# Attention: the second transposes of the probabilities moved ahead of the next unit's first G products

### What is the reference?

```python
def mha(xq, ctx, wq, wk, wv, wo, bo):        # 32 sequences of 64 tokens, 16 heads of 64
    q = (xq @ wq).reshape(b, sq, H, DH).transpose(0, 2, 1, 3)
    k = (ctx @ wk).reshape(b, sk, H, DH).transpose(0, 2, 1, 3)
    v = (ctx @ wv).reshape(b, sk, H, DH).transpose(0, 2, 1, 3)
    scores = jnp.einsum('bhqd,bhkd->bhqk', q, k) / math.sqrt(DH)
    attn = jax.nn.softmax(scores, axis=-1)
    out = jnp.einsum('bhqk,bhkd->bhqd', attn, v)
    return out.transpose(0, 2, 1, 3).reshape(b, sq, INNER) @ wo + bo
```

### What was edited?

On ScalarE, VectorE and TensorE alike, the second half of the transposes (PT_high, PT_low and PT with 1) goes directly behind the first, ahead of the first two G of the next unit. ScalarE and VectorE change as TensorE does:

```diff
 # scalar engine
                 if n >= 1:
                     PT_high(n - 1, 0)
+                    PT_high(n - 1, 1)
                 if n + 1 < ITEMS:
                     G_high(n + 1, 0)
                     G_high(n + 1, 1)
-                if n >= 1:
-                    PT_high(n - 1, 1)
                 if 0 <= n < ITEMS:
                     exps(n, 0)
 # vector engine
                 if n >= 1:
                     PT_low(n - 1, 0)
+                    PT_low(n - 1, 1)
                 if n + 1 < ITEMS:
                     G_low(n + 1, 0)
                     G_low(n + 1, 1)
-                if n >= 1:
-                    PT_low(n - 1, 1)
                 if 0 <= n < ITEMS:
                     sums(n, 0)
 # tensor engine
                 if n >= 1:
                     PT(n - 1, 0)
+                    PT(n - 1, 1)
                 if n + 1 < ITEMS:
                     G(n + 1, 0)
                     G(n + 1, 1)
-                if n >= 1:
-                    PT(n - 1, 1)
                 if 0 <= n < ITEMS:
                     less_max(n, 0)
```

### What did one profiled run look like?

How to read it: one execution, slowest core, us unless ns; L and a number is a source line. 1 busy time by engine, 2 the same in 40 slices (tenths; PEclk the granted TensorE clock), 3 DMA queues, 4 the chain that set the end, 5 groups by cost and what they waited for, 6 DMA issues and landing times. The chain is left out here.

```text
span 1024.3 us, 32088 instructions
## 1 busy us (share of the span) xinstructions
PE 908.9 (89%) x13472; PEld 717.0 (70%) x13472; DVE 739.2 (72%) x1834; ACT 479.2 (47%) x899; POOL 565.5 (55%) x516
## 2 busy tenths in 40 slices
PE   3478668999999999999998997999999999998886
PEld 3356556777878787778776875778777777777554
DVE  5666675776867677676769665877878778787665
ACT  2134322423232322323232225778787787877752
POOL 3588831334343433434354555767676876767673
PEclk9555555999999999999999998999999999999998
DMA  9212007342223232222233320000000000000001
GB/s 252 40 40 67 3 1 158 94 113 70 80 52 82 67 83 66 63 84 65 84 86 99 110 83 1 3 4 3 3 3 4 3 3 4 3 3 3 3 1 42
DMA packets 46532, 51.81 MB, mean 51 GB/s; under 512 B 22165, under 2 KB 37302, under 8 KB 46390
## 3 DMA queue, kind: packets, MB, share of 16 engines
q1 hardware_dynamic: 43472, 48.78, 18.4%
q10 hardware_dynamic: 2918, 1.01, 0.6%
HBM read 48.20 MB, written 1.57 MB: 49 GB/s over the span
## 5 line engine op out<-in xcount | busy, mean ns | idle before, releaser
L760 POOL TENSOR_TENSOR ex<-ex,xn 128x512 f32<-128x512 f32 x128 | 163.8, 1280 | 247.5 <-ACT thcb L1013 160.4
L1013 ACT ACTIVATE thcb<-ps 128x512 f32<-128x512 f32 x132 | 78.9, 598 | 204.6 <-PE ps L1873 198.7
L846 POOL TENSOR_TENSOR wu<-encC,wu 128x1024 f16<-128x1024 f32 x64 | 135.6, 2134 | 26.2 <-ACT encC L1091 26.1
L1888 PE MATMUL ps<-ex,wd 128*128 128x256 f32 x512 | 140.3, 396 | 1.3 <-POOL ex L760 0.9
L1439 DVE SCALAR_TENSOR_TENSOR ex<-thcb,ps 128x512 f32<-128x512 f32 x132 | 90.6, 686 | 49.3 <-ACT thcb L1013 44.5
L1873 PE MATMUL ps<-xnT,wg 128*128 128x256 f16 x768 | 106.5, 275 | 1.5 <-DVE ex L1445 1.4
L840 POOL TENSOR_TENSOR wd<-wd,a_sum 128x512 f32<-128x512 f32 x64 | 66.6, 1042 | 72.9 <-DVE a_sum L1570 72.7
L1873 PE MATMUL ps<-xnT,wu 128*128 128x256 f16 x768 | 106.1, 275 | 0.0
L1942 PE MATMUL ps<-wg,M 128*128 128x128 f16 x1536 | 97.4, 221 | 2.0 <-DVE wg L1539 2.0
L1942 PEld LDWEIGHTS ps<-wg,M 128*128 128x128 f16 x1536 | 92.3, 99 | 6.8 <-DVE wg L1539 2.4
L1813 PEld LDWEIGHTS ps<-eb,encC 128*128 128x128 f16 x3072 | 86.7, 98 | 14.1 <-DVE eb L1305 7.3
(11 more groups left out here) (335 smaller groups left out, 1767.4 us busy)
## 6 DMA issues: line engine op xcount, KB each, us to landing
xn<-coef_rows SPq DMA_DIRECT2D x128, 256.0 KB, 4.0
thcb<-in_L_ffn_Wg SPq DMA_DIRECT2D x8, 256.0 KB, 3.7
thcb<-in_L_ffn_Wu SPq DMA_DIRECT2D x8, 256.0 KB, 3.6
wd<-in_L_ffn_Wd SPq DMA_DIRECT2D x2, 1024.0 KB, 10.3
xtok<-in_x SPq DMA_DIRECT2D x4, 256.0 KB, 6.5
thcb<-in_ctx SPq DMA_DIRECT2D x2, 512.0 KB, 11.4
wu<-in_L_xcond_attn_wq SPq DMA_DIRECT2D x2, 512.0 KB, 11.0
wu<-in_L_xcond_attn_wk SPq DMA_DIRECT2D x2, 512.0 KB, 10.7
```

Source lines behind the costliest of these rows:

```text
L760: nc.gpsimd.tensor_tensor(hid[:, side(m, n), :], gu[:, side(m, n), :], other, ALU.mult)\
L846: nc.gpsimd.tensor_tensor(z[:, 1, 8 * u:8 * u + 8, :], a_Zc[:, u], z[:, 0, 8 * u:8 * u + 8, :], ALU.subtract)\
L1013: nc.scalar.activation(th[:, side(m, n), :], bank(side(m, n)), ACT.Tanh, scale=0.5 / WSCALE)\
L1888: last = mm(bank(5)[:, half * HT:(half + 1) * HT], wd[:, 2 * q + p, :], hid[:, side(m, n), p * HT:(p + 1) * HT], start=(n == 0 and p == 0) ...
```

### What were the times without the change?

| | before |
|---|---|
| median of three runs | 1026.65 us |
| the profiled execution | 1026.17 us |
| its span | 1024.3 us |
| TensorE busy (PE) | 908.9 us, 89% |
| VectorE busy (DVE) | 739.2 us, 72% |
| GpSimd busy (POOL) | 565.5 us, 55% |
| ScalarE busy (ACT) | 479.2 us, 47% |

### Did it help?

| | before | after |
|---|---|---|
| median | 1026.54 us (20 runs) | 1024.53 us (20 runs, 1022.88 to 1028.08) |
| the profiled execution | 1026.17 us | 1025.07 us |
| its span | 1024.3 us | 1023.1 us |

A forecast was written before the change was run, and what follows sets the result against it. TensorE was taken to have the least slack in the attentions, with VectorE's chain taking back most of the wait saved before O. 1026.6 less 5.1 (3.1 plus 2.0) gave about 1021.5 us; predicted 1021.3, between 1015.5 and 1026.9.

The forecast's parts named there:

- a sum of 5.1 us saved: Whole kernel: 3.1 us kept by the fourth units plus 2.0 us from units not fully chained, taken off 1026.6 us.
- That step of the forecast: Attention stage: TensorE has least slack; its regular hole before O, 22 waits, 10.3 us in 300 us, would close.
- the bound of 11 us: TensorE's hole in front of O, scaled from 29 units to 31, is worth at most 11 us; less than half expected.
- VectorE's chain would take nearly all of the saving back: First and second units: back transposes wait for the gather, normalised rows' transposes for VectorE, so they gain next to nothing.
- The fourth turns' term: Fourth units keep their saving in front of O: eight at 0.51 us, less two, make 3.1 us.
- the exception: Two of the eight fourth units also wait for a gather, so their 0.51 us each is not counted.
- a quarter of the remaining 8 us, for units that are not fully chained, adds 2.0: Of the 8 us left after the fourth units' 3.1, a quarter stays saved where VectorE's chain is not continuous: 2.0 us.
- The feared other side: ScalarE's G copies start one transpose copy later, VectorE stands 0.3 us in sixteen first and second units: 1031 us; slower by over 0.5%: 0.06.

### Why was the prediction right in direction and too large in size?

The forecast was 1021.3 us, between 1015.5 and 1026.9, from a sum of 5.1 us saved, which gives 1021.5; measured were 2.0 us by the medians and 2.8 by the ratio (1024.53 us, 0.27% less). The time lies inside the range. A gain of over 0.5% had been given a chance of 0.48 and one within 0.5%, which came, 0.46.

**What the change did.** TensorE's idle time in front of O, 10.3 us in 22 waits between 640 and 940 us, is gone, and TensorE was the engine that set the time there (busy 76.31 of 80 us in the stretch from 700 to 780 us before the change). That step of the forecast held, as did the bound of 11 us that was put on it.

**Where it went, turn by turn.** A turn is one pass of the loop, four make a stage, and O of one unit is made in each. The forecast said that in the first and second turns VectorE's chain would take nearly all of the saving back, and that the fourth keeps it. The table has start of O to start of O, from unit 21 to unit 25, in us. The column names the turn in which the interval ends, so the second holds the first turn's transposes back, and the third holds the second turn's transposes of the normalised rows:

| kernel | fourth | first | second | third | sum |
|---|---|---|---|---|---|
| before | 10.20 | 10.19 | 10.84 | 10.64 | 41.87 |
| changed | 9.62 | 9.62 | 10.91 | 11.13 | 41.28 |
| new order in third and fourth turns only | 9.62 | 10.20 | 10.84 | 10.62 | 41.28 |
| new order in first and second turns only | 10.20 | 9.62 | 10.90 | 11.14 | 41.86 |
| changed, gather earlier | 9.62 | 9.62 | 10.12 | 11.13 | 40.49 |
| changed, normalised rows' transposes behind Z | 9.62 | 9.62 | 10.91 | 10.06 | 40.21 |

The main cause of the small result is that VectorE's chain takes most of the saving back at the next place where TensorE needs it. O starts 0.36 to 0.58 us sooner after the maxima in three turns of four. In the first turn the transposes back then wait for the gather, VectorE's copy of O out of PSUM: its chain from the first low half of PT to the gather's end takes 5.52 us in either order, and from O to the transposes back it is 3.61 us where it was 3.03. In the second the transposes of the normalised rows wait for VectorE, 7.0 us in seven turns where they waited 3.2. Only the fourth turn's 0.58 us stays. The experiments bear this out. From O of unit 0 to O of unit 28 it took 294.86 us before, 291.21 with the whole change, 291.23 with the new order in third and fourth turns only, and 294.67 with it in first and second turns only. Both waits can be removed: with VectorE's gather 0.9 us earlier the 28 turns took 285.68 us, 5.5 less, and with six Z products moved into the wait of the second turn 283.14 us, 8.1 less. So the savings were turned into waits, and were not the price of moving the G copies back by one transpose copy. Not all of the 5.5 and 8.1 us is returned saving: the gather's move brought 1.35 us without the change too, and 3.2 of the 7.0 us of the second turns' waiting were there before.

**The fourth turns' term.** Eight fourth turns at 0.51 us, less two that also wait for a gather, made 3.1 us. Two fourth turns also hold transposes of a later stage's rows (x2), which wait for the gather. Measured over whole stages (the pieces at both ends of the 28 turns taken as one), those without x2 transposes gained 0.58 to 0.59 us each and the two with them 0.36, together the 3.65 us of the 28 turns. The eighth fourth turn, in the last stage, has no G left to go ahead of, and its interval was 9.01 us before and is 9.00 after. So the exception was right in kind (TensorE waits 1.3 us in all for the gather in front of the x2 transposes), and that six turns at 0.51 us came near the sum of five at 0.58 and two at 0.36 is in part luck.

**The step that failed** is "a quarter of the remaining 8 us, for units that are not fully chained, adds 2.0". First and second turns gave next to nothing: with the new order in them alone the 28 turns took 294.67 us instead of 294.86, 0.19 less. The term had no row behind it. Without it the forecast's 5.1 us would have been 3.1, near the 3.65 us that the 28 turns gave.

**What was left out** is what stands behind the attentions. At the last stage's second turn, the first feed-forward norm depends on a long chain through VectorE and GpSimd. There TensorE arrives earlier and waits 2.10 us instead of 1.60. In the profiled execution its granted clock then averaged 0.64 over 4.80 us, and six Z products (2.64 us instead of 1.46) and S (2.07 instead of 1.56) ran long. The two together cost 2.14 of the 4.04 us that the kernel was ahead. That TensorE's clock follows how busy the engine has been recently is what the Trainium skill says too (TensorE: Matmul & The Clock Gate, What's actually happening). By that rule the slow products belong to the wait ahead of them, and the trace agrees as far as it goes: the granted clock was 1.00 until 939.25 us, with TensorE busy 2.98 of the 5.07 us before it. But two other kernels had the same stretch ahead, 2.98 us busy of 5.07 and of 5.08 with a wait of 2.10 us in it, and full-speed products behind it, so the length of the wait does not decide it alone. With Z put into that wait, the turn takes 11.05 us instead of 13.99, and the kernel 1022.18 us instead of 1024.53, though the intervals of these two overlap and 1.03 us were lost again two turns on.

Some more is lost in the feed-forward: at O of the last unit the changed kernel is 1.89 us ahead, at the start of the last product group 0.72 (1017.86 us instead of 1018.58). In both kernels the clock falls once more around a wait of 2.96 and 2.95 us for the last gather, on other products in each. Before:

```profile
975.78 0.66 PE L1931 MATMUL ps<-ident,wd 128*128 128x128 f32 x4 [2.96 <-DVE wd L1577]
976.27 1.97 PE L2037 MATMUL ps<-xT,w1h 128*128 128x512 f16 x6
...
978.28 0.75 DVE L1626 SCALAR_TENSOR_TENSOR ex<-ps,b1c,ex 128x512 f32<-128x512 f32 x1 [2.56 <-PE ps L2037]
```

And after:

```profile
973.88 1.07 PE L1929 MATMUL ps<-ident,wd 128*128 128x128 f32 x4 [2.95 <-DVE wd L1576]
974.75 2.76 PE L2035 MATMUL ps<-xT,w1h 128*128 128x512 f16 x6
...
977.55 0.75 DVE L1625 SCALAR_TENSOR_TENSOR ex<-ps,b1c,ex 128x512 f32<-128x512 f32 x1 [3.72 <-PE ps L2035]
```

Before, it falls in the course of the first f_up group (the feed-forward's first products, L2037), afterwards already at the transposes. From the start of these transposes to VectorE's operation on the products it takes 2.50 us before, 3.67 after, and 2.12 with the new order in third and fourth turns only, where these products run at full speed. The 1.17 us between the first two are the loss. This is read from the traces and was not tried.

**The feared other side** was that VectorE would stand 0.3 us for the G copies in sixteen turns, for 1031 us. It did not: VectorE's G low halves follow the transposes' low halves without a gap, and its chain from these to the gather takes 5.52 us in a first turn in either order. But with the new order in first and second turns alone the kernel took 1028.62 us, 0.2% more than before (ratio 1.0022, 1.0011 to 1.0033), although its 28 turns were 0.19 us faster. 0.5 us of it is the longer wait in the last stage. The rest of the medians' difference was not located: in the one profiled execution, 3.2 us were lost ahead of the attentions, in code that is the same, so its cause stays open.

### What carries over to other kernels?

A wait on the busiest engine is worth what is left of it at the next place where that engine meets the same slower chain; follow the chain to that place before counting the wait, turn by turn, since turns with extra work behave otherwise than plain ones. Where an engine arrives too early at a wait, moving independent work of its own into the wait (six Z products here, 8.1 us in the attentions on top of the change) brought more than removing the wait in front (3.65 us). A term of the sum that has no row of its own is best set to zero.

### What did the runs show of the hardware?

A wait of 2.10 us on TensorE was followed by slow products in one profiled execution (granted clock 0.64 over the next 4.80 us) and by full-speed ones in two others (after the change with late transposes of the normalised rows, and with the new order in first and second turns only), although TensorE had been busy 2.98 us in the 5.07 or 5.08 us ahead in all three. Waits of 1.60 us in front of the same transposes were followed by full-speed ones before the change, with the new order in third and fourth turns only, and in the kernel before with the earlier gather. One of 2.50 us, in the changed kernel with the earlier gather, was followed by slow ones, the transposes themselves (0.98 us instead of 0.63) and six Z products (2.77 instead of 1.46):

```profile
938.61 0.98 PE L2017 MATMUL ps<-ident,wd 128*128 128x128 f32 x4 [2.50 <-DVE wd L1616]
```

Slow products also came behind a shorter wait. Between O of the last unit but one and O of the last, TensorE waits 1.46 or 1.47 us in front of six products. They took 1.47 us in five profiled executions and 2.47 to 2.60 in three, and those three had run at full speed behind the waits of 0.80, 1.60 and 2.10 us above. In the execution with the wait of 2.10 us and the slow products, that turn took 2.14 us more than before, of which the wait is 0.50.

After the change, the kernel's time goes with the mean granted clock of the execution: the eleven executions at 0.916 or 0.917 took 1024.48 to 1028.08 us, and the nine at 0.919 to 0.924 took 1022.88 to 1024.06. The profiled one is of the first kind, so the loss traced above need not be in every execution.

The modelled ends of matmuls hide short waits: in first turns before the change 0.4 us in all were shown, yet a gather 0.9 us earlier made the interval that holds them 0.27 us shorter in each of seven.
